# Expert block with gathered rows: a new order of the opening operations and two weight loads begun behind gathers

## What was changed

Before, three of the four weight loads are issued at the start, and the fourth behind the fourth gather. After, two are issued at the start, the third waits for a mark that GpSimd writes behind the first gather, and the fourth for one behind the third gather. The lists of all engines get a new order: on GpSimd the first two items' roots come behind the third gather instead of the fourth; on TensorE `total` of the third expert moves behind the first transposes, eight fillers stand between its Gram product and them, and the products y of items 0 to 3 are cut in three parts and laid between those of z; on VectorE the gate masks move to the front, and the weight splits, statistics and activations change places; on ScalarE likewise. In the sync list, the transpose of activation 2 moves ahead of `transpose_h(5)` and the fourth w_ffn load ahead of the transpose of activation 3.

```diff
-WARM_UP = (2, 1, 2, 5)
-WARM_BETWEEN = 3
+WARM_UP = (2, 1, 8)
+WARM_BETWEEN = 2
...
-        gathered_mark = sb("gathered_mark", [P, 1])
+        gathered_mark = sb("gathered_mark", [P, 2])
...
             for s in range(S):
-                if s == LATE_KEY:
-                    sp.wait_ge(first_gathered, 1)
+                if s >= LATE_KEY - 1:
+                    sp.wait_ge(first_gathered, s - LATE_KEY + 2)
                 sp.dma_start(ct_stage[:, s], ct[s].rearrange("(k p) n -> p k n", p=P)).then_inc(ct_loaded[s], 16)
...
             load_w(2)
+            transpose_act(2)
             transpose_h(5)
-            transpose_act(2)
+            load_w(3)
             transpose_act(3)
-            load_w(3)
             transpose_h(6)
...
             gather(0)
+            nc.gpsimd.memset(gathered_mark[:, 0:1], 0.0).then_inc(first_gathered, 1)
             gather(1)
             gather(2)
+            nc.gpsimd.memset(gathered_mark[:, 1:2], 0.0).then_inc(first_gathered, 1)
+            item_root(0)
+            item_root(1)
             gather(3)
-            nc.gpsimd.memset(gathered_mark[:], 0.0).then_inc(first_gathered, 1)
-            item_root(0)
+            item_root(2)
             gather(4)
-            item_root(1)
+            item_root(3)
             gather(5)
             gather(6)
-            item_root(2)
-            item_root(3)
             item_root(4)
+            gather(7)
             item_root(5)
-            gather(7)
+            scale_tables()
+            item_root(6)
             gather(8)
             gather(9)
-            item_root(6)
-            scale_tables()
             item_root(7)
...
             hT_hi(0)
+            norm(1)
             ct_hi(2, 0)
-            norm(1)
-            ct_hi(2, 1)
+            hT_hi(1)
             silu_of(0)
-            hT_hi(1)
             norm(2)
             act_hi(0)
             hT_hi(2)
+            ct_hi(2, 1)
+            silu_of(1)
             norm(3)
...
             keep_warm(WARM_UP[1])
             gram(2)
             keep_warm(WARM_UP[2])
-            pe.wait_ge(traced, 2)
-            total(total_of(2, 1), ct_squares[:, 2:3])
-            keep_warm(WARM_UP[3])
...
+            def y_hi_by_hi(q):
+                if q >= 2:
+                    pe.wait_ge(x2_ready, q - 1)
+                pe.wait_ge(actT_landed[q % 3], landings(0, q))
+                product_of_parts(y_bank(q), actT[q % 3], q, 0, 0, first=True)
+
+            def y_lo_by_hi(q):
+                product_of_parts(y_bank(q), actT[q % 3], q, 1, 0)
+
+            def y_hi_by_lo(q):
+                pe.wait_ge(ct_lo_ready, q + 1)
+                product_of_parts(y_bank(q), actT[q % 3], q, 0, 1, last=True).then_inc(y_done, 1)
...
             transpose_h(0)
+            pe.wait_ge(traced, 2)
+            total(total_of(2, 1), ct_squares[:, 2:3])
             keep_warm(WARM_BETWEEN)
             z_hi_by_hi(0, 0)
             z_lo_by_hi(0, 0)
+            transpose_h(1)
             z_hi_by_lo(0, 0)
-            transpose_h(1)
             gram(3)
             z_hi_by_hi(1, 1)
+            transpose_h(2)
             z_lo_by_hi(1, 1)
-            transpose_h(2)
             z_hi_by_lo(1, 1)
             pe.wait_ge(traced, 3)
             total(total_of(3, 1), ct_squares[:, 3:4])
             z_hi_by_hi(2, 2)
+            z_lo_by_hi(2, 2)
             transpose_h(3)
-            z_lo_by_hi(2, 2)
+            y_hi_by_hi(0)
+            y_lo_by_hi(0)
+            y_hi_by_lo(0)
             z_hi_by_lo(2, 2)
-            product_y(0, 0)
+            z_hi_by_hi(3, 3)
             transpose_h(4)
-            z_hi_by_hi(3, 3)
+            z_lo_by_hi(3, 3)
+            y_hi_by_hi(1)
             pe.wait_ge(tables_ready, 1)
             keys = {q: key_of(q) for q in (4, 5)}
             z_hi_by_hi(4, keys[4])
-            z_lo_by_hi(3, 3)
+            y_lo_by_hi(1)
+            z_hi_by_lo(3, 3)
             z_lo_by_hi(4, keys[4])
-            z_hi_by_lo(3, 3)
+            y_hi_by_lo(1)
             z_hi_by_lo(4, keys[4])
...
             ct_scales(first_total_ps[:, 0:1], 0, 1, 1)
+            gates_of_rows()
             product_scales(0, 1)
             trace(1)
             ct_lo(0, 0)
             ct_scales(squares_ps[:, TOTALS_AT + 1:TOTALS_AT + 2], 1, 1, 2)
             first_rows(0)
+            ct_lo(0, 1)
+            first_rows(1)
+            first_norm()
             trace(2)
-            ct_lo(0, 1)
+            first_rows(2)
             ct_scales(squares_ps[:, TOTALS_AT + 2:TOTALS_AT + 3], 2, 1, 3)
-            first_norm()
-            first_rows(1)
+            hT_lo(0)
             ct_lo(1, 0)
-            hT_lo(0)
             ct_lo(1, 1)
-            first_rows(2)
-            ct_lo(2, 0)
+            product_scales(1, 1)
+            hT_lo(1)
             activate(0)
...
```

More of the change, by code:

```diff
@@ L631, in _ @@
             hT_hi(2)
+            ct_hi(2, 1)
+            silu_of(1)
             norm(3)
-            silu_of(1)
+            act_hi(1)
             ct_hi(3, 0)
+            ct_hi(3, 1)
             hT_hi(3)
-            act_hi(1)
             norm(4)
             silu_of(2)
-            ct_hi(3, 1)
             hT_hi(4)
+            act_hi(2)
             norm(5)
-            act_hi(2)
             h_hi(5)
             silu_of(3)
+            act_hi(3)
+            silu_of(4)
             norm(6)
-            act_hi(3)
             h_hi(6)
-            silu_of(4)
             act_hi(4)
+            silu_of(5)
             norm(7)
-            silu_of(5)
             h_hi(7)
@@ L922, in _ @@
             z_hi_by_hi(4, keys[4])
-            z_lo_by_hi(3, 3)
+            y_lo_by_hi(1)
+            z_hi_by_lo(3, 3)
             z_lo_by_hi(4, keys[4])
-            z_hi_by_lo(3, 3)
+            y_hi_by_lo(1)
             z_hi_by_lo(4, keys[4])
-            product_y(1, 1)
+            y_hi_by_hi(2)
+            y_lo_by_hi(2)
             product_z(5, keys[5])
-            product_y(2, 2)
-            product_y(3, 3)
+            y_hi_by_lo(2)
+            y_hi_by_hi(3)
+            y_lo_by_hi(3)
+            y_hi_by_lo(3)
             for q in range(FIRST_STEADY, ITEMS):
@@ L1222, in _ @@
             first_rows(0)
+            ct_lo(0, 1)
+            first_rows(1)
+            first_norm()
             trace(2)
-            ct_lo(0, 1)
+            first_rows(2)
             ct_scales(squares_ps[:, TOTALS_AT + 2:TOTALS_AT + 3], 2, 1, 3)
-            first_norm()
-            first_rows(1)
+            hT_lo(0)
             ct_lo(1, 0)
-            hT_lo(0)
             ct_lo(1, 1)
-            first_rows(2)
-            ct_lo(2, 0)
+            product_scales(1, 1)
+            hT_lo(1)
             activate(0)
-            hT_lo(1)
             first_rows(3)
-            product_scales(1, 2)
             act_lo(0)
             trace(3)
+            hT_lo(2)
+            ct_lo(2, 0)
+            activate(1)
             first_rows(4)
-            hT_lo(2)
             ct_scales(squares_ps[:, TOTALS_AT + 3:TOTALS_AT + 4], 3, 1, 4)
+            act_lo(1)
             ct_lo(2, 1)
-            activate(1)
+            product_scales(2, 2)
             first_rows(5)
-            product_scales(3, 1)
             hT_lo(3)
-            act_lo(1)
-            first_rows(6)
[L1249 to L1259, removed]
+            ct_lo(3, 0)
+            activate(2)
+            ct_lo(3, 1)
+            act_lo(2)
+            hT_lo(4)
+            h_lo(5)
+            first_rows(6)
             late_act_scales()
             add_product(0)
+            activate(3)
+            add_product(1)
+            act_lo(3)
+            first_rows(7)
             activate(4)
-            add_product(1)
+            h_lo(6)
             act_lo(4)
             activate(5)
+            first_rows(8)
             add_product(2)
-            first_rows(8)
             h_lo(7)
```

## The computation

```
x = x + tanh(g_xattn) * experts(layernorm(x), token_ids, W)   # W: 4 experts, 512 x 512, f32
x = x + tanh(g_ffn)   * ffn(layernorm(x), ...)                # base + shared and top-2 routed LoRA

def experts(h, token_ids, W):           # h: 2048 rows of 512
    expert = min(clip(token_ids, 0, 24999) // 6250, 3)
    for e in range(4):
        z = h @ W[e].T                  # Wg, Wu and Wd are the same array
        y = (silu(z) * z) @ W[e].T
        out = where(expert == e, y, out)
```

## Baseline

| what | value |
|---|---|
| time, median of 3 runs (lowest to highest) | 198.03 us (197.71 to 198.6) |
| span of the profiled execution | 196.0 us |
| mean granted TensorE clock | 0.980 |
| TensorE matmul (PE) busy | 183.6 us, 94% of the span |
| VectorE (DVE) / ScalarE (ACT) / GpSimd (POOL) busy | 143.6 / 113.6 / 116.4 us |
| chain that ended last, by engine | PE 81%, POOL 8%, DVE 5%, issue 3%, ACT 1% |

### One profiled run, no edit

One profiled execution on the slowest core, in us unless ns is written; L12 is line 12 of the kernel. 1 busy time (PEld: TensorE's weight loads), 2 busy tenths in 40 slices (PEclk: granted clock), 3 DMA queues, 4 the chain that ended last, 5 costly groups with the idle time before them and its releaser, 6 DMA issues.

```text
span 196.0 us, 3771 instructions
## 1 busy us (share of the span) xinstructions
PE 183.6 (94%) x1087; PEld 103.9 (53%) x1087; DVE 143.6 (73%) x412; ACT 113.6 (58%) x210; POOL 116.4 (59%) x190
## 2 busy tenths in 40 slices
PE   6997989899999999999999999999999999999960
PEld 2383434444444454444444445567777777777730
DVE  4958889968866667999777665756877788776370
ACT  4564678564366783367666447154775777667310
POOL 5588855883476553224267656275877777775441
PEclk9969999999999999999999999999999999999995
DMA  3997527788799999355569998676699899899951
GB/s 71 376 306 230 171 85 185 187 202 150 159 195 212 214 212 203 68 106 113 100 145 209 204 245 195 114 183 167 107 115 145 132 144 117 122 139 133 134 98 66
DMA packets 59827, 31.63 MB, mean 161 GB/s; under 512 B 53105, under 2 KB 53105, under 8 KB 59810
## 3 DMA queue, kind: packets, MB, share of 16 engines
q1 hardware_dynamic: 54994, 18.58, 46.6%
q0 software_dynamic: 4816, 12.85, 30.6%
HBM read 10.71 MB, written 7.86 MB: 95 GB/s over the span
## 4 chain that ended last, share of the span: by engine, by line
PE 81%; POOL 8%; DVE 5%; issue 3%; ACT 1%; POOLq 1%
PE actT_ps L790 8%; PE y_ps L790 8%; PE z_ps L790 6%; PE ffn_b L790 6%; PE ffn_b L772 6%; PE ffn_a L772 6%; POOL xg L433 4%; PE actT_ps L795 4%; PE y_ps L795 4%; PE z_ps L795 3%; PE ffn_b L795 3%; PE ffn_b L776 3%; PE z_ps L772 3%; PE ffn_a L776 3%; PE y_ps L772 3%
## 5 line engine op out<-in xcount | busy, mean ns | idle before, releaser
L504 POOL DMA_INDIRECT out<-scaled,row_index x14 | 22.3, 1596 | 10.2 <-ACT scaled L614 4.6
L396 POOL TENSOR_SCALAR var_eps<-item_stats_t 128x1 f32<-128x1 f32 x19 | 7.7, 404 | 30.5 <-DVE item_stats_t L1124 30.2
L433 POOL DMA_INDIRECT xg<-x_rows,row_index x19 | 22.3, 1173 | 5.5 <-issue 4.2
L568 ACT ACTIVATE act_split<-act 128x512 f16<-128x512 f32 x19 | 11.9, 628 | 15.0 <-DVE act L1149 14.9
L772 PE MATMUL ffn_a<-w_split,hT 128*128 128x316 f16 x88 | 18.7, 296 | 0.0
L772 PE MATMUL ffn_b<-w_split,hT 128*128 128x314 f16 x88 | 18.4, 296 | 0.0
L446 POOL DMA_INDIRECT out<-xg,row_index x14 | 14.7, 1049 | 5.3 <-issue 3.0
L576 ACT ACTIVATE h<-xg,item_centre,item_rstd 128x512 f32<-128x512 f32 x18 | 14.5, 803 | 5.6 <-POOL item_centre L406 5.5
L790 PE MATMUL y_ps<-ct_split,actT 128*128 (+1 forms) x72 | 17.0, 379 | 0.0
L790 PE MATMUL actT_ps<-ct_split,actT 128*128 (+1 forms) x72 | 17.0, 379 | 0.0
L598 ACT ACTIVATE expd<-logits,neg_max 128x6 f32<-128x6 f32 x16 | 4.8, 300 | 18.6 <-DVE neg_max L1301 18.6
(11 more groups left out here) (230 smaller groups left out, 468.8 us busy)
## 6 DMA issues: line engine op xcount, KB each, us to landing
ct_stage<-ct SPq DMA_DIRECT2D x4, 1024.0 KB, 7.1
w_stage<-w_ffn SPq DMA_DIRECT2D x4, 315.0 KB, 3.8
hT<-h_split SPq DMA_TRANSPOSE x30, 3.8
xg<-x_rows,row_index POOLq DMA_INDIRECT x19, 4.0
actT<-act_split SPq DMA_TRANSPOSE x19, 3.8
out<-xg,row_index POOLq DMA_INDIRECT x16, 2.9
up_stage<-w_up SPq DMA_DIRECT2D x1, 224.0 KB
out<-scaled,row_index POOLq DMA_INDIRECT x14
```

The costliest lines, as they stand in the source:

```text
L433: nc.gpsimd.indirect_dma_start(cols(xg, q), None, x, bass.IndirectOffsetOnAxis(row_index[:, q:q + 1], 0)).then_inc(x_landed[q], 16)
L504: nc.gpsimd.indirect_dma_start(out, bass.IndirectOffsetOnAxis(row_index[:, q:q + 1], 0), scaled[t % 3][:], None, compute_op=ALU.add).then_ ...
L568: nc.scalar.activation(act_split[q % 2][:, 0:D], act[:], ACT.Copy).then_inc(act_hi_ready, 1)
```

## Measured

Slower: a run takes 4.2% more time than it did.

The changed kernel is slower: 206.41 us (median of 6 runs, 205.16 to 208.2) against 198.01 us (6 runs, 197.71 to 198.76), ratio 1.0421, 95% interval 1.0377 to 1.0465. The forecast was 199.3 us in a range of 197.6 to 200.8.

What follows compares the result with a forecast made beforehand. TensorE was taken as the bound, its time set by the opening: 2.5 to 3.5 us later, less gaps closed, a net loss of 1.2 to 2.2, taken as 1.3, giving 199.3 us, range 197.6 to 200.8.

Steps and rivals of the forecast that it cites:

- from about 37 us TensorE hardly idles to the end: TensorE from about 37 us to the end: hardly idles, so the time is set by how early it gets through the opening.
- The late load: Opening: third expert's weights, released at about 11.4, land near 17.3 us; TensorE idles from about 13.7 until then.
- The half clock: TensorE behind the opening's idle stretch: if half clock happens again, Gram product and fillers cost up to 1 us more.
- What is given back: TensorE between 18.24 and 36.20 us: most of 1.26 us of gaps can close, split output products fill others.
- the 0.98 us before the first product whose expert is read at run time: TensorE before the key-dependent product: the 0.98 us there stays.
- a net loss of 1.3 us: Whole kernel: 2.5 to 3.5 us later, less what is given back; net about 1.2 to 2.2, 1.3 taken.
- The forecast's way to a faster kernel: Opening: third weights land near 15.5 us, first transposes hardly later, gaps close: about 197.0 us; faster by over 0.5% 0.14.

## Review

### Why the prediction was wrong

**The main cause.** The change lost time in two places. The late load of the third expert's weights cost 3.3 us by itself: with the old order and only the two late loads moved, the kernel took 201.51 us against 198.25. The new order cost 3.0 us by itself, in a wait of TensorE for the transposed activations of item 3: with the new order and the third load at the start again, it took 201.23 us (a wait of 3.25 us and 2.5 us of slow products behind it, less what the new order gained ahead of them). Together they cost 8.4. In the profiled execution the first transposes start 5.1 us later, 1.2 us of idle time are gone behind them, and the wait with its slow products takes 6.8: 10.7 us, and the span grew by 10.5. With the load at the start and the gathers of items 8 and 9 moved out of that transpose's way, the kernel took 198.36 us, so these two explain the loss.

- **Step that failed: "from about 37 us TensorE hardly idles to the end".** True of the kernel before, and carried over to a new order without looking at what feeds TensorE there. Before, item 3's activations were split by 43.70 us and needed at 49.27, 5.6 us later. After, they were split at 49.57 and TensorE had reached their product at 52.94, 3.4 us later, hardly more than the 3.2 us that the DMA transpose takes without gathers beside it. In the changed kernel it took 8.48, since the gathers of items 8 and 9 were issued at 48.13 and 49.54, just ahead of it. The price in the profiled execution of the changed kernel: 5.28 us of wait and 1.54 us of slow products. With those gathers moved, and nothing else, the time fell from 206.41 to 201.36 us; with the split moved ahead of VectorE's added products, and nothing else, to 201.17, both about what the late load costs alone.
- **The late load: right mechanism.** The forecast put the load behind the first gather and its landing near 17.3 us. The Gram product that waits for it began at 18.24 in the profiled execution of the changed kernel, 4.40 us after TensorE was ready, and at 17.04 to 17.64 in three executions of other kernels with the late load.
- **The half clock: mis-sized.** The forecast gave it up to 1 us. After the 4.40 us of idling the mean granted clock was 0.53 from 18.24 to 24.18. The Gram product took 1.89 us (1.09 with the fillers moved ahead of it) and the eight fillers 3.62 (forecast 1.8 at full clock). From the start of the Gram product to the first transposes it took 5.1 us, where the forecast's 1.37 and 1.8 make 3.2: 1.9 us more. The first transposes were forecast 2.3 to 3.3 us late and were 5.1 late, and 3.5 and 3.8 in two executions with the same fillers whose weights landed earlier. With the fillers in the wait instead of behind it they were 1.5 late, and the kernel took 202.73 us (200.17 to 203.68). The Trainium skill ("TensorE: Matmul & The Clock Gate", What's actually happening) says that the default state is throttled and activity releases it; the trace agrees, with 0.53 behind the first wait and 0.62 behind the second.
- **What is given back: about right in size, not in place.** Before, TensorE idled 33.63 - 31.39 = 2.24 us between 18.24 and 51.87. After, between the first transposes and the second wait, it idled 29.60 - 28.57 = 1.03 us. So 1.2 us came back, and the forecast took 1.3 off its 2.5 to 3.5. But it said that the 0.98 us before the first product whose expert is read at run time (37.18 us) stay, and they fell to 0.32.
- **Even without the second wait the forecast was too low.** It took a net loss of 1.3 us, out of 1.2 to 2.2. With the wait gone by either edit (201.36 and 201.17 us) about 3.1 us were left. In the execution with the split moved ahead the first transposes were 3.8 us late, the product behind item 3's 2.7 (54.61 instead of 51.87), and the span was 3.3 longer; what lost the last 0.6 was not isolated.
- **The forecast's way to a faster kernel** (the first gather lands sooner, the weights land near 15.5, the clock stays up, gaps close) came in part. The first gather landed in 3.7 us instead of 4.6, and in 3.6 with the load back at the start, so that is not the load's doing. Gaps closed, as said. But the clock fell, and no run shows the weights near 15.5: the load took 5.6 to 6.6 us from its issue at 11.4 to 11.6. Even with the load early and the wait removed the new order took 198.36 us, no less than before.

Left open: 3.3 and 3.0 make 6.3, not 8.4. Runs of the changed kernel differ by 3 us, and in the profiled ones the wait was 5.28 us with the late load, 3.25 without, and 1.86 with the late load and the fillers moved into its wait; why it differs was not isolated. Nor was how much the transfers queued behind the transpose add once it is late.

### What to carry to other kernels

When a list of operations is reordered, take each consumer on the bounding engine and compare the time from its producer's end to its own turn with the transfer between them; a slack of 3.4 us for a transfer of 3.2 us holds only while nothing else is in the transfer's way. Look at what else the DMA queues carry in that stretch, as here a transfer that landed in 3.2 us alone took 5.2 to 8.5 beside gathers. Put filler products into a wait, not behind it: behind the wait of 4.40 us the eight fillers were work on the critical path, and took 3.62 us at half the clock.

### What the runs showed of the hardware

A DMA transpose of 128 x 1024 f16 that meets two indirect gathers of 256 KB lands much later, and the two together move less than the transposes alone. Landing times of the same transpose: 3.2 us with no gather in flight (both runs with the gathers moved), 5.2 when issued 0.28 us ahead of the first gather, and 5.9, 6.5 and 8.48 when issued 0.05 us behind the second, the last in the slowest execution of the changed kernel. The queue's lines in the DMA view (packets, MB, time as a share of 16 engines), first of the kernel before from 42 to 44 us:

```profile
q1 hardware_dynamic: 1639, 0.40, 118.7%
```

and of the changed kernel from 53 to 55 us:

```profile
q1 hardware_dynamic: 371, 0.09, 69.4%
q0 software_dynamic: 32, 0.12, 49.1%
```

In both stretches q1 carries transposes, in packets of about 240 bytes; in the second q0 carries the gathers. Alone, a packet took on average 118.7% x 32 engine-us / 1639 = 0.023 us; beside the gathers on q0 69.4% x 32 / 371 = 0.060 us, and 0.21 MB moved in the 2 us instead of 0.40. The Trainium skill ("DMA: Bandwidth & Descriptors", Queues, rings and completion order) says that each DMA engine takes turns between the queues that have work, a packet at a time. The trace agrees so far as both queues move on in the same stretch; it does not show why a packet takes that much longer.
